# Ending the last two pairs of a conditional adapter tile by tile: four stores of 128 KB in place of two of 256 KB

### Which function is being tuned?

```python
def adapter(x, cond, down_project, down_gamma, down_beta, up_project, up_gamma, up_beta):
    dg, db = cond @ down_gamma, cond @ down_beta          # 64 x 64
    ug, ub = cond @ up_gamma, cond @ up_beta              # 64 x 256
    w_down = down_project[None] * dg[:, None, :] + db[:, None, :]
    act = relu(einsum('bsd,bdh->bsh', x, w_down))
    w_up = up_project[None] * ug[:, None, :] + ub[:, None, :]
    up = einsum('bsh,bhd->bsd', act, w_up)
    return x + (up + x)
```

### What was edited?

Pairs 14 and 15 are handled by tiles of 256 columns. GpSimd does the last addition of pair 14 in two instructions, and SyncE's queue stores each tile after its own. VectorE does the addition of 2x to pair 15 in two instructions, and ScalarE's queue stores each of these. Stores are then rows of 1 KB for each partition where they were of 2 KB. The branch for `BY_DVE` in `add_x` is gone, as pair 15 no longer goes through it.

```diff
--- before.py
+++ after.py
@@ -111,6 +111,8 @@
         ub_added = sem("ub_added")
         resid_ready = sem("resid_ready")
         out_ready = sem("out_ready")
+        late_tile_added = sem("late_tile_added")
+        last_tile_ready = sem("last_tile_ready")
 
         block = ctx.enter_context(nc.Block())
 
@@ -133,11 +135,15 @@
                 if g == 2:
                     sp.dma_start(up_cond[:, 1, :], up_beta).then_inc(up_beta_in, 16)
 
-            for g in range(NG - 1):
+            for g in range(NG - 2):
                 tiles = tiles_of(FIRST[g], SIZES[g])
                 sp.wait_ge(out_ready, FIRST[g + 1])
                 sp.dma_start(out_rows[:, tiles, :], out_sb[:, tiles, :]).then_inc(out_done, 16)
-            sp.wait_ge(out_done, 16 * NG)
+            for j in range(2):
+                tile = slice(2 * (LAST - 1) + j, 2 * (LAST - 1) + j + 1)
+                sp.wait_ge(late_tile_added, j + 1)
+                sp.dma_start(out_rows[:, tile, :], out_sb[:, tile, :]).then_inc(out_done, 16)
+            sp.wait_ge(out_done, 16 * (NG + 2))
 
         @block.gpsimd
         def _(pool):
@@ -160,6 +166,15 @@
                 tiles = tiles_of(n, 1)
                 nc.gpsimd.tensor_tensor(out_sb[:, tiles, :], out_sb[:, tiles, :], ub_part[:, BY_POOL.index(n) % UB_SLOTS],
                                         ALU.add).then_inc(out_ready, 1)
+
+            def add_ub_by_tile(n):
+                pool.wait_ge(resid_ready, n + 1)
+                for j in range(2):
+                    pool.wait_ge(ub_part_ready, 2 * BY_POOL.index(n) + j + 1)
+                    tile = slice(2 * n + j, 2 * n + j + 1)
+                    nc.gpsimd.tensor_tensor(out_sb[:, tile, :], out_sb[:, tile, :],
+                                            ub_part[:, BY_POOL.index(n) % UB_SLOTS, j:j + 1, :],
+                                            ALU.add).then_inc(late_tile_added, 1)
 
             def add_chunks(g):
                 cols = 2 * SIZES[g] * P
@@ -199,7 +214,7 @@
             add_ub(11)
             add_ub(12)
             add_ub(13)
-            add_ub(14)
+            add_ub_by_tile(14)
 
         @block.scalar
         def _(act_e):
@@ -297,8 +312,10 @@
             scale_ub(13)
             move_sum(15)
             scale_ub(14)
-            act_e.wait_ge(resid_ready, NP)
-            act_e.dma_start(out_rows[:, tiles_of(LAST, 1), :], out_sb[:, tiles_of(LAST, 1), :]).then_inc(out_done, 16)
+            for j in range(2):
+                tile = slice(2 * LAST + j, 2 * LAST + j + 1)
+                act_e.wait_ge(last_tile_ready, j + 1)
+                act_e.dma_start(out_rows[:, tile, :], out_sb[:, tile, :]).then_inc(out_done, 16)
 
         @block.vector
         def _(dve):
@@ -346,14 +363,20 @@
 
             def add_x(n):
                 dve.wait_ge(act_sum_ready, n + 1)
-                if n in BY_DVE:
-                    dve.wait_ge(ub_added, 2 * (BY_DVE.index(n) + 1))
-                elif n in SUM_FIRST:
+                if n in SUM_FIRST:
                     dve.wait_ge(ug_part_ready, n + 1)
                 tiles = tiles_of(n, 1)
                 nc.vector.scalar_tensor_tensor(out=out_sb[:, tiles, :], in0=x_sb[:, tiles, :], scalar=2.0,
                                                in1=up_home(n)[:, :, 0:D],
                                                op0=ALU.mult, op1=ALU.add).then_inc(resid_ready, 1)
+
+            def add_x_by_tile(n):
+                for j in range(2):
+                    tile = slice(2 * n + j, 2 * n + j + 1)
+                    dve.wait_ge(ub_added, j + 1)
+                    nc.vector.scalar_tensor_tensor(out=out_sb[:, tile, :], in0=x_sb[:, tile, :], scalar=2.0,
+                                                   in1=up_home(n)[:, j:j + 1, 0:D],
+                                                   op0=ALU.mult, op1=ALU.add).then_inc(last_tile_ready, 1)
 
             def add_ub(n):
                 dve.wait_ge(act_sum_ready, n + 1)
@@ -409,7 +432,7 @@
             multiply_ug(15)
             add_x(14)
             add_ub(15)
-            add_x(15)
+            add_x_by_tile(15)
 
         @block.tensor
         def _(pe):
```

### What does the profiler show before the change?

One profiled execution on the slowest core, in us unless ns is written; L12 is line 12 of the kernel. 1 busy time (PEld: TensorE's weight loads), 2 busy tenths in 40 slices (PEclk: granted clock), 3 DMA queues, 4 the chain that ended last, 5 costly groups with the idle time before them and its releaser, 6 DMA issues.

```text
span 41.8 us, 1098 instructions
## 1 busy us (share of the span) xinstructions
PE 33.3 (80%) x373; PEld 23.3 (56%) x373; DVE 28.4 (68%) x52; ACT 27.2 (65%) x70; POOL 30.1 (72%) x37
## 2 busy tenths in 40 slices
PE   0999979999999999999999999999999766000000
PEld 0997765858868649658756756548795322000000
DVE  2000240744974969998899997799999899998100
ACT  0192415056999969997994999798699499900000
POOL 3200000677399999999999999999999999999000
PEclk9999999999999999999999999999999999999755
DMA  0297999999999998104544304802900920844991
GB/s 0 37 288 173 349 236 273 392 353 376 380 368 408 408 398 310 49 16 163 188 151 163 104 8 176 325 0 94 404 12 20 408 90 0 333 176 176 372 392 63
DMA packets 4262, 9.02 MB, mean 216 GB/s; under 512 B 992, under 2 KB 1440, under 8 KB 4256
## 3 DMA queue, kind: packets, MB, share of 16 engines
q1 hardware_dynamic: 3728, 8.49, 55.0%
q10 hardware_dynamic: 528, 0.46, 3.7%
HBM read 4.75 MB, written 4.19 MB: 214 GB/s over the span
## 4 chain that ended last, share of the span: by engine, by line
PE 73%; DVE 9%; issue 7%; ACT 2%; DVEq 0%
PE down_ps L470 20%; PE up_ps L507 17%; PE down_ps L483 13%; PE xT_ps L453 12%; PE down_ps L419 7%; DVE out_sb L354 5%; DVE down_ps L363 2%; DVE up_ps L344 2%; PE up_ps L437 2%; PE up_ps L441 2%; ACT xT L218 1%; PE up_ps L424 1%; ACT act_sum L234 0%; DVE warm_sb L305 0%; DVE xT_ps L344 0%
## 5 line engine op out<-in xcount | busy, mean ns | idle before, releaser
L161 POOL TENSOR_TENSOR out_sb<-out_sb,ub_part 128x512 f32<-128x512 f32 x15 | 18.9, 1274 | 0.2
L244 ACT ACTIVATE ub_part<-ub,act_sum 128x256 f32<-128x256 f32 x30 | 13.5, 501 | 0.1
L344 DVE TENSOR_TENSOR up_ps<-up_ps,ug 128x512 f32<-128x512 f32 x14 | 9.5, 697 | 2.4 <-ACT act_sum L234 2.1
L218 ACT ACTIVATE xT<-xT_ps 128x512 f32<-128x512 f32 (+1 forms) x11 | 8.6, 785 | 3.0 <-PE xT_ps L453 2.7
L354 DVE SCALAR_TENSOR_TENSOR out_sb<-x_sb,up_ps 128x512 f32<-128x512 f32 x14 | 9.4, 681 | 0.3
L169 POOL TENSOR_TENSOR chunk_sum<-xT 128x256 f32<-128x256 f32 (+1 forms) x5 | 4.7, 947 | 6.7 <-ACT xT L218 6.7
L470 PE MATMUL down_ps<-xT,dp_sb 128*64 128x128 f32 (+1 forms) x88 | 9.3, 331 | 0.2 <-ACT xT L218 0.2
L507 PE MATMUL up_ps<-up_sb,act 64*128 64x257 f32 x56 | 8.9, 413 | 0.0
L154 POOL TENSOR_TENSOR down_sum<-scaled 128x128 f32<-128x128 f32 (+1 forms) x11 | 6.3, 579 | 0.8 <-DVE scaled L324 0.6
L453 PE MATMUL xT_ps<-ident,x_sb 64*128 64x64 f32 x128 | 6.5, 232 | 0.0
L453 PEld LDWEIGHTS xT_ps<-ident,x_sb 64*128 64x128 f32 x128 | 5.6, 143 | 1.6 <-issue 1.1
(11 more groups left out here) (34 smaller groups left out, 16.0 us busy)
## 6 DMA issues: line engine op xcount, KB each, us to landing
x_sb<-in_x SPq DMA_DIRECT2D x5, 512.0 KB, 7.3
out<-out_sb SPq DMA_DIRECT2D x5, 512.0 KB, 2.8
x_sb<-in_x SPq DMA_DIRECT2D x6, 256.0 KB, 4.3
out<-out_sb SPq DMA_DIRECT2D x5, 256.0 KB, 2.0
out<-out_sb ACTq DMA_DIRECT2D x1, 256.0 KB, 2.6
up_sb<-in_L_cond_up_project ACTq DMA_DIRECT2D x2, 64.0 KB, 3.6
up_cond<-in_L_cond_up_gamma SPq DMA_DIRECT2D x1, 128.0 KB, 3.9
up_cond<-in_L_cond_up_beta SPq DMA_DIRECT2D x1, 128.0 KB, 4.0
```

What stands on the lines that cost most here:

```text
L161: nc.gpsimd.tensor_tensor(out_sb[:, tiles, :], out_sb[:, tiles, :], ub_part[:, BY_POOL.index(n) % UB_SLOTS], ALU.add).then_inc(out_ready, 1)
L218: nc.scalar.activation(xT[:, g % 2, 0:2 * cols].rearrange("d (m r p) -> d r m p", r=2, p=HALF), xT_ps[:, :, 0:cols].rearrange("d r (m p) - ...
L244: nc.scalar.activation(ub_part[:, i % UB_SLOTS, j, :], ub[:, :], ACT.Copy, scale=act_sum[:, n, j:j + 1]).then_inc(ub_part_ready, 1)
L344: nc.vector.tensor_tensor(block_ps, block_ps, ug[:, :].unsqueeze(1).to_broadcast([P, 2, D]), ALU.mult).then_inc(ug_part_ready, 1)
```

### What were the times without the change?

| | |
|---|---|
| median of three runs | 44.34 us (43.93 to 45.74) |
| the profiled execution | 43.61 us, span of its instructions 41.8 us |
| busy share of the span | TensorE matmul 80%, GpSimd 72%, VectorE 68%, ScalarE 65% |
| stores | 4.19 MB written to memory, 4.75 MB read |

### What happened to the run time?

The kernel now needs 0.9% more time.

The kernel after the change took 44.44 us (median of 24 runs) against 44.13 us of the kernel before in the same comparison; the ratio is 1.009, with a 95% interval of 1.006 to 1.012. That is about 0.4 us more (0.009 x 44.13).

The account below looks back on a forecast made before the run. The prediction took the end to be bound by 1.06 MB moving through full DMA engines at nearly 390 GB/s. Its terms, -0 on the path and +0.1 us for extra packets, gave 44.4 us, range 43.8 to 45.0.

Parts of the forecast that it names:

- The path: Last stores: byte total and its start stay, so the end stays; counted as -0 in the sum.
- the backlog of the DMA engines: Last stores: 1.06 MB at nearly 390 GB/s, begun when pair 13 is finished, set the end, not the last add.
- the extra packets: Stores of pairs 14 and 15: 256 more packets, 1 KB for 2 KB, 5 to 10 ns each, add 0.1 to 0.15 us.
- the adds end later: Last adds by tile: GpSimd ends near 38.8 us (+0.2), VectorE near 39.1 (+0.3); bytes still arrive before the line runs dry.
- packets of 1 KB might cost as much as larger ones: Last stores: 76 ns per 1 KB packet, 1.1 us more, 45.4 us; slower by over 2% was given 0.07.
- a smaller last store might land sooner: End of kernel: the smaller last store lands sooner behind its last byte, worth 0.3 us, about 44.0; no chance of its own.

### Why was the prediction right in its time and short in its terms?

The change made the kernel 0.9% slower (44.44 us against 44.13, interval 0.6 to 1.2%). The main cause is that the last 0.52 MB leave in packets of 1 KB where they were 2 KB, while the DMA engines are the limit: they moved these bytes at 339 GB/s in place of 387, at a full busy share, and the time from the issue of the store of pairs 12 and 13 to the end grew from 4.38 to 4.61 us. With the adds, the number of stores and their issues as before, and only the rows cut into packets of 1 KB by a gap in the buffer, the kernel lost 0.5% (interval 0.15 to 0.9%); with only the stores made by tile it also lost 0.5% (0.25 to 0.8%), and in both that time was 4.59 us; with only the adds by tile it lost nothing (ratio 0.9972).

The forecast was 44.4 us, 0.1 us more than the 44.34 taken for the kernel before. That it was hit to 0.04 us is luck: two misses, of the time before and of the cost of the packets, cancelled. The path was forecast rightly.

Point by point:

- That the backlog of the DMA engines, and not the last add, sets the end: right. They are full from 0.8 us after the store of pairs 12 and 13 to the last byte, before and after, so the first tile's store, 0.5 us earlier, only joins the line. The experiment behind it: with pairs 12 and 13 stored one by one, which leaves the engines idle for 0.4 us ahead of pair 14, the by-tile change took the ratio to the kernel before from 0.9967 to 0.9897, a gain of 0.7%, where behind the backlog it costs. Storing them one by one gave little without that change: the time from pair 13's store to the end was 4.30 us in place of 4.38, so the backlog held the end back by little more than the two last pairs need of themselves.
- That the extra packets cost 0.1 to 0.15 us at 5 to 10 ns a packet: the right term, mis-sized. By the rates of the last stretch, a packet of 2 KB took 85 ns of an engine (19.2 engine-us for 0.464 MB) and one of 1 KB 48 ns (22.2 engine-us for 0.475 MB), so each cut costs 11 ns, and 256 of them over 16 engines 0.18 us. The estimate had compared packets of 2.6 KB and 1.8 KB, means over stores with long and short rows, of which neither was a small one. The rows of 4 KB ahead (pairs 12 and 13, stored together) went at 378 GB/s at a share of 0.96, an estimated 394 at a full share, so from 4 KB to 2 KB hardly anything was lost and the cost of a cut is not one figure for every length. The forecast was +0.1 us; measured was +0.3 us between the medians and +0.4 by the ratio. The kernel before came out at 44.13.
- That the adds end later, by 0.2 us on GpSimd and 0.3 on VectorE, and are hidden: GpSimd ended 0.15 us later (1.34 us after the store of pairs 12 and 13 in place of 1.19). VectorE ended 0.14 us earlier (1.23 in place of 1.37), since two adds of 256 columns took 0.74 us together, 409 ns each, and not 0.97, and the first no longer waits until the `ub` part of both tiles is added. The price had been taken from another operand mix of the same instruction, at 484 ns. Neither touched the end: with the adds alone the DMA engines had no gap.
- That packets of 1 KB might cost as much as larger ones, 76 ns, and add 1.1 us for 45.4 us: no, a packet of 1 KB took 48 ns and one of 2 KB 85. The sum was off as well: 256 more packets of 76 ns over 16 engines are 1.2 us.
- That a smaller last store might land sooner behind its last byte: not seen. From the last bytes (at 41.0 us before and 43.1 after) to the end of the span it is 0.8 us in both.

Open is a part of the sum. The packets account for about 0.2 us by the traces and by both experiments with rows of 1 KB and the adds of before, the whole change for 0.3 us by its medians and 0.4 by its ratio. The intervals (1.0015 to 1.0087 with only the rows cut, 1.006 to 1.012 with the whole change) overlap, so this may be spread; but the adds alone were if anything faster, and no run here shows a second cost.

The Trainium skill, page "DMA: Bandwidth & Descriptors", section "Specifications", gives 512 B as the least transfer for line rate. By that row 1 KB would be free; the trace differs, 339 GB/s against 387 in the same tail, and the measurement decides. The section "Why small descriptors are slow (HBM only)" of the same page names a fixed overhead of about 3 cycles a packet; the trace agrees that a packet has a cost beside its bytes, and puts it at 11 ns for a row of 2 KB cut in two.

### What carries over to other kernels?

Before a last store is cut into smaller ones, see whether the DMA engines are already full when it is issued: if they were, as here, an earlier store won nothing, and the shorter rows cost. Move the start of the backlog first (here the store of pairs 12 and 13, one by one), and cut the last tiles only once the trace shows a gap: the first step alone gave 43.95 us against 43.99, no difference clear of noise, and both together 43.51. Rows of 1 KB per partition in place of 2 KB cost about 12% of the store rate in this tail (339 GB/s against 387), which a gap must repay.

### What did the runs show of the hardware that was not expected?

- With pairs 14 and 15 each stored as two stores of 64 partitions, rows still 2 KB: the DMA engines stayed busy (0.94) but moved only 195 GB/s over 1.3 us, the first 0.26 MB, and 328 GB/s for the rest, where stores of all 128 partitions had moved 387, and the kernel took 44.97 us against 43.87. Why the first half was so slow no run here shows. The Trainium skill, page "DMA: Bandwidth & Descriptors", section "Rules for kernel authors", advises against two transfers to disjoint partition halves, since they share the same engines; the trace agrees with the advice, and shows more than sharing: for half of the bytes the rate itself was about half.
- Two adds of 256 columns on VectorE took 0.74 us together against 0.69 us for one of 512, where on GpSimd two of 256 took 1.41 us and one of 512 took 1.27.
